# Earlier neighbour selection and a reordered first U product in a k-nearest-neighbour message-passing kernel

## What was changed

VectorE's first tail subtractions of batch 1 are joined (tiles 0 and 1 in one operation), and the last of the four goes to GpSimd. TensorE multiplies out the norms of batch 0 before the last feature tile of all its Gram rows instead of after row 0. ScalarE halves the norms earlier, copies row 3 before row 0, and copies row 0 only after VectorE has formed that row's rank. Rank 0 of batch 0 waits for its Gram row instead of its own copy, ranks 2 and 3 of batch 0 are formed in one operation, and so are the T tails of the two halves in the first block. In the first U of batch 0, the heads of both feature halves come before the tails of the first.

```diff
@@ gpsimd
+            pool.wait_ge(xyz_tail_ready[1], CT - 1)
+            pool.wait_ge(xyz_head_ready[1], CT)
+            pool.tensor_tensor(xyz_tail[:, 1, CT - 1, :], xyz[:, 1, CT - 1, :],
+                               xyz_head[:, 1, CT - 1, :].bitcast(FP32), ALU.subtract).then_inc(last_xyz_tail_ready, 1)
             pool.wait_ge(squares_ready[1], 2)
             add_squares(0, 1, pairs_ready[1])
@@ scalar
             def own_copy(b, r):
                 cols = COPIED[r]
+                if (b, r) == (0, 0):
+                    se.wait_ge(ve_rank_ready[0], 1)
                 se.wait_ge(gram_done[b], ENDING.index(r) + 1)
...
             square(1, 0)
+            half_norms(0)
             square(1, 1)
+            own_copy(0, 3)
             own_copy(0, 0)
-            half_norms(0)
-            own_copy(0, 3)
             own_copy(0, 1)
             square(1, 2)
             own_copy(0, 2)
@@ vector
+            def xyz_tail_pair(b, c):
+                ve.wait_ge(xyz_head_ready[b], c + 2)
+                ve.tensor_tensor(xyz_tail[:, b, c:c + 2, :], xyz[:, b, c:c + 2, :],
+                                 xyz_head[:, b, c:c + 2, :].bitcast(FP32),
+                                 ALU.subtract).then_inc(xyz_tail_ready[b], 2)
+
+            def form_ranks(b, r, count):
+                if r == 0:
+                    ve.wait_ge(norms_copied[b], 1)
+                    ve.wait_ge((gram_done if b == 0 else own_copied)[b], 1)
+                if r + count > 1:
+                    ve.wait_ge(mirror_done[b], r + count - 1)
+                if count == 1:
+                    ve.tensor_tensor(rank[:, b, r, :], gram[b][r][:, :], norms[:, b, :],
+                                     ALU.subtract).then_inc(ve_rank_ready[b], 1)
+                else:
+                    ve.tensor_tensor(rank[:, b, r:r + 2, :], pair[2 * b + r // 2][:, :, :],
+                                     norms[:, b:b + 1, :].to_broadcast([P, 2, N]),
+                                     ALU.subtract).then_inc(ve_rank_ready[b], 2)
...
             def t_tails(b, k):
-                for h in range(H):
-                    ve.wait_ge(t_head_ready[b], made(k, H, h + 1))
-                    ve.tensor_tensor(t_tail[:, b, h:NT:H, :], t_ps[b][h][:, :].rearrange("p (j o) -> p j o", j=TPB),
-                                     t_head[:, b, h:NT:H, :].bitcast(FP32), ALU.subtract).then_inc(t_tail_ready[b], 1)
+                ve.wait_ge(t_head_ready[b], made(k, H, H))
+                ve.tensor_tensor(t_tail[:, b, :, :].rearrange("p (j h) o -> p h j o", h=H),
+                                 pair[1 - b][:, :, :].rearrange("p h (j o) -> p h j o", j=TPB),
+                                 t_head[:, b, :, :].rearrange("p (j h) o -> p h j o", h=H).bitcast(FP32),
+                                 ALU.subtract).then_inc(t_tail_ready[b], H)
...
-            xyz_tails(1, range(CT))
-            for r in range(NT):
-                choose(0, r)
+            xyz_tail_pair(1, 0)
+            xyz_tails(1, [2])
+            form_ranks(0, 0, 1)
+            choose(0, 0)
+            form_ranks(0, 1, 1)
+            choose(0, 1)
+            form_ranks(0, 2, 2)
+            choose(0, 2)
+            choose(0, 3)
+            form_ranks(1, 0, 1)
             choose(1, 0)
+            form_ranks(1, 1, 1)
             choose(1, 1)
+            form_ranks(1, 2, 1)
             choose(1, 2)
             t_tails(0, FIRST)
             choose(1, 3)
@@ tensor
             def gram_tiles(b, c, tiles=range(NT)):
-                pe.wait_ge(xyz_tail_ready[b], c + 1)
+                if (b, c) == (1, CT - 1):
+                    pe.wait_ge(last_xyz_tail_ready, 1)
+                else:
+                    pe.wait_ge(xyz_tail_ready[b], c + 1)
...
             gram_tiles(0, 2)
-            gram_tiles(0, 3, ENDING[:1])
             pe.wait_ge(consts_ready, 5)
             column_norms(0)
-            gram_tiles(0, 3, ENDING[1:])
+            gram_tiles(0, 3, ENDING)
...
             mixed_heads(0, 0, u_ps[0][0])
+            mixed_heads(0, 1, u_ps[0][1])
             mixed_tails(0, 0, u_ps[0][0])
-            mixed_heads(0, 1, u_ps[0][1])
             pe.wait_ge(row_copied[1], 1)
             mix_tile(0, 3)
             mixed_tails(0, 1, u_ps[0][1])
```

More of the change, by code:

```diff
@@ L113, in knn_message_passing @@
         xyz_tail_ready = [sem(f"xyz_tail_ready{b}") for b in range(B)]
+        last_xyz_tail_ready = sem("last_xyz_tail_ready")
         gram_done = [sem(f"gram_done{b}") for b in range(B)]
```

## The program it belongs to

```python
d2 = sq[:, :, None] + sq[:, None, :] - 2.0 * einsum('bdn,bdm->bnm', xyz, xyz)
_, idx = top_k(-d2, 8)
for i in range(4):
    p = where(points >= 0, points, 0.01 * points)
    g = take_along_axis(p[:, :, None, :], idx_t, axis=3)
    c = einsum('oi,bin->bon', w_center[i], p)
    gn = einsum('oi,bikn->bokn', w_neighbor[i], g)
    points = (c + gn.sum(axis=2)) / 9.0 + points
```

## Where the time went without the edit

| | |
|---|---|
| time, median of 3 | 79.3 us (78.9 to 79.37) |
| the profiled execution's own time | 78.62 us |
| its span in the trace | 76.8 us |
| PE busy | 73.7 us (96%) |
| PE weight load busy | 62.8 us (82%) |
| DVE busy | 60.2 us (78%) |
| ACT busy | 46.4 us (60%) |
| POOL busy | 17.4 us (23%) |
| chain that ended last | PE 96% |

### Its profile

The page is one execution under the profiler, slowest core; times in us unless marked ns, Lnnn a source line. Parts: engine busy times, 40 slices in busy tenths (PEclk is TensorE's granted clock), DMA queues, the critical chain, the costliest instruction groups (busy, mean ns, idle before and its releaser), DMA issues.

```text
span 76.8 us, 1125 instructions
## 1 busy us (share of the span) xinstructions
PE 73.7 (96%) x412; PEld 62.8 (82%) x412; DVE 60.2 (78%) x99; ACT 46.4 (60%) x86; POOL 17.4 (23%) x29
## 2 busy tenths in 40 slices
PE   5999999999999999999999999999999999999970
PEld 4679969997999977788988888898888888988870
DVE  0079898999999999777699978779987768999440
ACT  6299999998756996956725073881409295410000
POOL 6200017799999780000000000000000000000000
PEclk9999999999999999999999999999999999999999
DMA  0998996003033633000000000000000000000734
GB/s 0 311 284 308 381 396 230 9 0 68 0 68 75 130 73 68 0 9 0 4 0 0 0 0 0 0 0 0 0 0 9 0 0 0 0 0 0 273 137 137
DMA packets 6757, 5.70 MB, mean 74 GB/s; under 512 B 4064, under 2 KB 4832, under 8 KB 6752
## 3 DMA queue, kind: packets, MB, share of 16 engines
q1 hardware_dynamic: 6752, 5.64, 23.6%
HBM read 3.67 MB, written 1.05 MB: 61 GB/s over the span
## 4 chain that ended last, share of the span: by engine, by line
PE 96%; DVE 0%; issue 0%
PE pair L525 39%; PE pair L450 19%; PE pair L513 14%; PE pair L489 7%; PE pair L518 7%; PE pair L549 4%; PE pair L472 2%; PE pair L466 2%; DVE feat L410 0%; PE pair L480 0%; PE pair L483 0%
## 5 line engine op out<-in xcount | busy, mean ns | idle before, releaser
L525 PE MATMUL pair<-mix,t_tail 128*128 128x512 f32 (+2 forms) x68 | 17.8, 383 | 0.0
L525 PE MATMUL pair<-mix,t_head 128*128 128x512 f32 (+2 forms) x68 | 17.6, 381 | 0.0
L525 PEld LDWEIGHTS pair<-mix,t_tail 128*128 128x128 f32 x68 | 12.4, 188 | 2.6 <-DVE t_tail L381 0.3
L525 PEld LDWEIGHTS pair<-mix,t_head 128*128 128x128 f32 x68 | 12.2, 188 | 2.3 <-issue 0.3
L292 ACT ACTIVATE act_head<-feat 128x512 fp32r<-128x512 f32 x12 | 7.5, 627 | 9.9 <-DVE feat L399 9.9
L513 PE MATMUL pair<-wt_parts,act_head 128*128 128x512 f32 x48 | 11.9, 391 | 0.0
L404 DVE TENSOR_TENSOR act_tail<-act,act_head 128x512 fp32r<-128x512 f32 x12 | 8.3, 692 | 3.9 <-ACT act L293 3.8
L450 PE MATMUL pair<-xyz_head 128*128 128x256 f32 (+1 forms) x32 | 10.8, 352 | 0.0
L513 PEld LDWEIGHTS pair<-wt_parts,act_head 128*128 128x128 f32 x48 | 8.8, 188 | 1.7
L285 ACT ACTIVATE t_head<-pair 128x512 fp32r<-128x512 f32 x12 | 6.5, 597 | 6.1 <-PE pair L518 6.1
L450 PE MATMUL pair<-xyz_tail,xyz_head 128*128 128x256 f32 (+1 forms) x32 | 9.8, 310 | 0.0
(11 more groups left out here) (50 smaller groups left out, 99.4 us busy)
## 6 DMA issues: line engine op xcount, KB each, us to landing
xyz<-ctx_dram SPq DMA_DIRECT2D x8, 256.0 KB, 4.4
feat<-x_dram SPq DMA_DIRECT2D x2, 512.0 KB, 7.7
out_dram<-feat SPq DMA_DIRECT2D x3, 256.0 KB, 2.0
wt<-wt_dram SPq DMA_DIRECT2D x1, 512.0 KB, 6.5
out_dram<-feat SPq DMA_DIRECT2D x1, 192.0 KB, 1.9
left_t<-left SPq DMA_TRANSPOSE x7, 2.5
out_dram<-feat SPq DMA_DIRECT2D x1, 64.0 KB, 1.6
```

What stands on the lines that cost most here:

```text
L525: mm = pe.matmul(ps[:, cols], part[:, b, m, t * P:(t + 1) * P], mix[:, b, m, cols], start=(start and m == 0), stop=(stop and m == NT - 1))
```

## Timing with the edit

Change in run time: +0.64%.

The changed kernel took 79.48 us (median of 12 executions, 78.88 to 79.82), the kernel before 79.03 us (12 executions beside it): a ratio of 1.0064, with a 95% interval of 1.0034 to 1.0094. It is slower by about half a microsecond. The profiled execution took 79.34 us, with a span of 77.6 us (76.8 before).

A forecast was written before the change was run, and what follows sets the result against it. The prediction took TensorE to bound the kernel: 0.4 us gained in the first U less 0.2 us at the mirrors of batch 0, about 0.2 to 0.3 us less, giving 79.0 us with a range of 78.4 to 79.5 us.

The forecast's parts named there:

- TensorE bounds the kernel, and a faster selection on VectorE brings little.: TensorE is 96% of the chain of waits; VectorE's selection shortens by 0.6 to 0.9 us, but TensorE rarely waits for it.
- In the first U the wait of about 0.23 us for the T tails goes, and the short gaps around the mixing tile of batch 1 give 0.1 to 0.2 us more: a gain of 0.4 us.: First U on TensorE: heads put between and sooner T tails remove 0.23 us; mixing-tile gaps may give 0.1 to 0.2 us.
- The mirrors cost 0.1 to 0.3 us.: Mirrors of batch 0: row 0's copy waits for its rank on VectorE; later copies may make TensorE stand 0.1 to 0.3 us.
- GpSimd matters only where TensorE waits for it.: Whole kernel: TensorE's matmuls run back to back from 4 us, so VectorE, ScalarE and GpSimd matter only where TensorE waits.
- The way to the other side: Batch 0: late joined tails on VectorE slip row 0's rank, copy and mirrors a microsecond, about 80.2 us; over 1% slower: 0.09.

## Afterwards

### Why the prediction was wrong

The prediction said 79.0 us, a gain of 0.2 to 0.3 us; the kernel took 79.48 us against 79.03, which is 0.64% slower and just inside the predicted range, but on the other side of no change.

The main cause is the new treatment of batch 0's first row: its Gram row is finished after the norms, its copy on ScalarE waits for its rank on VectorE, and row 3 goes ahead of it. That part alone, put into the old kernel, took 79.66 us against 78.97 (ratio 1.009, 1.0057 to 1.0124); with the extra tail on GpSimd alone the ratio was 1.001 (0.9972 to 1.0049), with the new order of U alone 0.9972 (0.9935 to 1.0009). In the changed kernel it costs TensorE twice: 0.09 us at the mirrors of batch 0, and 0.25 us net ahead of the first U of batch 1. The second cost comes about so. ScalarE stands 0.16 us for TensorE's norms and 0.16 us for the rank, and reaches its last square of batch 1 3.76 us after TensorE, with the first three feature tiles of batch 0 done, starts on the fourth and the norms; before, it was 3.32 us. GpSimd sums those squares and then works without a gap for 12.1 us, so all its later work slips, the preparation of marked row 1 of batch 1 for its transpose among it (5.28 us after the first T product, 4.90 before). SyncE is busy 1.19 to 1.28 us with each transpose, so the last one slips too, then the last copy into the mixing matrix, and TensorE waits before U of batch 1: 10.88 us after the first T product instead of 10.63. With one square of the changed kernel moved ahead of those copies on ScalarE, and nothing else, that distance was 10.52 us and the wait was gone, at 79.17 us (1.0024, 0.9984 to 1.0064). With GpSimd made later by a second tail, the distance grew by 0.85 us and so did GpSimd's preparation of that row.

Step by step:

- *TensorE bounds the kernel, and a faster selection on VectorE brings little.* Right. VectorE marked the last row of batch 0 by 20.34 us instead of 20.75, which is 0.77 us sooner after TensorE's start on the fourth feature tile and the norms, inside the estimate of 0.6 to 0.9 us; then it stood still until TensorE's Gram of batch 1 was copied, as its timeline in the changed kernel shows:

```profile
21.18 0.69 DVE L377 TENSOR_TENSOR rank<-pair,norms 128x512 f32<-128x512 f32 x1 [0.84 <-ACT gram L247]
```

- *In the first U the wait of about 0.23 us for the T tails goes, and the short gaps around the mixing tile of batch 1 give 0.1 to 0.2 us more: a gain of 0.4 us.* This is the step that failed; in the changed kernel this stretch lost 0.25 us. The wait did go: from the start of U of batch 0 to the mixing tile TensorE took 2.75 us instead of 2.95. But another wait follows it. Even before, U of batch 1 began 0.10 us after the last copy into the mixing matrix (31.55 and 31.65 us), so TensorE's earlier arrival counts only as far as that copy comes earlier. With the order of U changed alone, the distance from the first T product to U of batch 1 fell by 0.09 us, from 10.63 to 10.54; the time of that run (0.9972, 0.9935 to 1.0009) would also allow the 0.2 us of the forecast, so the 0.09 us rest on the trace. And the forecast put a later mixing matrix at nothing, although it knew of the gaps around the mixing tile: in the changed kernel the matrix was complete 10.78 us after the first T product, against 10.53 before, and U of batch 1 began 0.10 us behind it again.
- *The mirrors cost 0.1 to 0.3 us.* The mechanism was right; in the changed kernel it was 0.09 us, and about 0.37 us with the first-row part alone, where the tails were not shortened on VectorE.
- *GpSimd matters only where TensorE waits for it.* True as a sentence, but the prediction followed ScalarE's delay only to the mirrors, and not through the last square to GpSimd, the transposes and the mixing matrix. That branch cost 0.25 us net, or 0.34 us against the 10.54 us that the order of U alone reached.
- *The way to the other side* was named as row 0's rank, its copy and the mirrors slipping by a microsecond, because VectorE's joined tails end late, for 80.2 us (how that time is added up is not said; 79.3 us and a microsecond are 80.3). The first row was the right place. The joined tails were not the reason: with four single tails on VectorE the copy of row 0 waited longer, 0.44 us instead of 0.16. And the larger cost came out some 18 us later.

The Trainium skill, in "SBUF — State Buffer", section "SBUF: two separate sides", says that a VectorE instruction with two SBUF inputs and a GpSimd instruction that reads SBUF exclude each other, and whichever starts second waits. The trace agrees where the last tail was put on VectorE beside GpSimd's sums: it took 1.67 us instead of 0.69, and GpSimd's next operation 0.89 us instead of 0.42. VectorE's ranks, one input of which is in PSUM, kept their 0.68 us beside GpSimd's sums.

What stays open: the traces account for 0.34 us of the measured difference of about 0.5 us, which is inside its interval of 0.27 to 0.74. In the six other runs the change of the two distances (last feature tile to first T product, and on to U of batch 1) agrees with the change of the time within 0.12 us. With the norms before the last feature tile TensorE meets them 0.7 us sooner, and where VectorE's sums of squares come late it waits there for them: 0.19 us in the profile of the first-row part alone, and as much in that of the doubled tail. In its own profile the changed kernel had 0.28 us to spare; how often it pays was not measured. The three pieces of the first-row part (norms first, row 3 ahead of row 0, row 0's copy behind its rank) were not timed one by one, nor were the joined operations.

### What to carry to other kernels

A wait is worth only what the next wait on the same engine leaves of it: before counting a stall as gain, look what the following instruction was released by, and how close behind it came (here 0.10 us). When an operation on a helper engine is made to wait, follow everything behind it in that engine's order, not only its own reader; here a copy's wait moved a square, and through a GpSimd queue without a gap it came out some 18 us later as a wait of TensorE. Compare profiles by distances between fixed points of the work, since the pace of TensorE's first products alone, the same in the program, moved everything behind them by up to 0.75 us.

### What the runs showed of the hardware

- An elementwise subtraction of two SBUF tiles on VectorE (128x512) took 1.67 us while GpSimd summed two SBUF tiles, 0.69 us by itself.
- A DMA transpose of one 128x512 bf16 row block held SyncE's queue for 1.19 to 1.28 us, so two that came ready closer together than that went out one behind the other (28.43 us, with its row ready at 28.13).
- GpSimd's subtraction of the tail took 1.30 us, against 0.69 on VectorE, and cost nothing that the time shows (1.001, 0.9972 to 1.0049) where GpSimd would have stood for ScalarE's square.
- TensorE's first Gram products started 0.43 us apart (128x512, at 5.38 and 5.81 us) in one profile and 0.23 us apart (5.11 and 5.34) in another, behind the same fifteen bf16 products and with the first Gram product at 4.15 and 4.14 us. 512 columns in 0.43 us are 1.2 GHz, the lower of the two clock levels, while the granted clock of the profile reads 1.00 in both.
